# Last expert of a routed mixture: activations of all chunks kept, output halves finished one behind the other

## What was changed

In the last expert the high and low parts of all 8 chunks are kept, in the weight buffer that the expert before no longer needs, and raw gelu outputs use four buffers, two of them in `stage`. TensorE does layer 1 and the high matmuls of output half 0 chunk by chunk, then the eight low matmuls of half 0, signals `half_done`, and then all 24 matmuls of half 1. VectorE weighs and adds half 0 after `half_done` and half 1 after `l2_done` (`finish_last`). The batch numbers of the last group are loaded into registers five at a time, after the loops of the first and of the second expert, and no longer in the last group. An add waits for the add two before it instead of the one before; padding slots get alternate batch numbers so that neighbours differ. Nothing is taken out of the number of matmuls or of stored bytes.

```diff
@@ -181,6 +183,22 @@
         def w_of(i):
 
             return w_buf[i % 2]
+
+        def kept(part, j, n):
+
+            return w_of(E + 1)[:, part, j * KEEP:j * KEEP + n]
+
+        def chunk_of(j, n, keep):
+
+            if keep:
+                return kept(0, j, n), kept(1, j, n)
+            return g_hi[:, j % 2, 0:n], g_lo[:, j % 2, 0:n]
+
+        def raw_of(j, n, keep):
+
+            if keep and j % 4 >= 2:
+                return stage[:, j % 2, 0:n]
+            return g_f[:, j % 2, 0:n]
 
         def group_bounds(eng):
 
@@ -355,18 +373,20 @@
                     act.wait_ge(tanh_done, s + 1)
                     seed(buf)
 
-            def gelu_chunk(g, j, e, n, very_first=False):
+            def gelu_chunk(g, j, e, n, very_first=False, keep=False):
 
                 c = g * NCH + j
                 act.wait_ge(l1_done, c + 1)
                 if not very_first:
-                    act.wait_ge(glo_done, c - 1)
-                act.activation(g_f[:, j % 2, 0:n], hp[j % 2][:, 0:n], ACT.Gelu_apprx_tanh,
+                    act.wait_ge(glo_done, c - 3 if keep and j >= 2 else c - 1)
+                act.activation(raw_of(j, n, keep), hp[j % 2][:, 0:n], ACT.Gelu_apprx_tanh,
                                bias=par[:, S_B1 + e * NCH + j:S_B1 + e * NCH + j + 1]).then_inc(gelu_done, 1)
                 act.wait_ge(gelu_done, c + 1)
-                if not very_first:
+                if keep:
+                    act.wait_ge(l2_done, c - NCH + 1)
+                elif not very_first:
                     act.wait_ge(l2_done, c - 1)
-                act.activation(g_hi[:, j % 2, 0:n], g_f[:, j % 2, 0:n], ACT.Copy).then_inc(ghi_done, 1)
+                act.activation(chunk_of(j, n, keep)[0], raw_of(j, n, keep), ACT.Copy).then_inc(ghi_done, 1)
 
             def piece_high(n):
 
@@ -440,7 +460,9 @@
                                     piece_high((q + 2) * NP + m)
                     else:
                         for j in range(NCH):
-                            gelu_chunk(r + NG, j, e, n)
+                            if j == 2:
+                                act.wait_ge(piece_done, (q + 2) * NP)
+                            gelu_chunk(r + NG, j, e, n, keep=True)
 
         @block.vector
         def _(dve):
@@ -452,11 +474,11 @@
                 ins.then_inc(dve_math, 1)
                 dve.wait_ge(dve_math, count[0])
 
-            def split_lo(g, j, n):
+            def split_lo(g, j, n, keep=False):
                 c = g * NCH + j
+                hi, lo = chunk_of(j, n, keep)
                 dve.wait_ge(ghi_done, c + 1)
-                dve.tensor_tensor(g_lo[:, j % 2, 0:n], g_f[:, j % 2, 0:n], g_hi[:, j % 2, 0:n].bitcast(F32),
-                                  ALU.subtract).then_inc(glo_done, 1)
+                dve.tensor_tensor(lo, raw_of(j, n, keep), hi.bitcast(F32), ALU.subtract).then_inc(glo_done, 1)
 
             def piece_low(n):
 
@@ -655,7 +677,9 @@
             gate_slots()
             shared_out(NG - 2, yp)
             dve.wait_ge(list_mm, 1)
-            dve.tensor_copy(slot_b[0:1, WIDE:WIDE + NSLOT], lists[0:1, 0:NSLOT]).then_inc(batches_done, 1)
+            parity = con[0:1, C_IOTA:C_IOTA + 2].unsqueeze(1).to_broadcast([1, NSLOT // 2, 2])
+            dve.tensor_tensor(slot_b[0:1, WIDE:WIDE + NSLOT].rearrange("p (a n) -> p a n", n=2),
+                              lists[0:1, 0:NSLOT].rearrange("p (a n) -> p a n", n=2), parity, ALU.max).then_inc(batches_done, 1)
             dve.wait_ge(batches_done, 1)
             gather_first()
             gate_weights()
@@ -680,14 +704,22 @@
                 else:
                     dve.sem_inc(y_read, 1)
 
+            def order_add(done, s):
+
+                dve.wait_ge(add_done, done + (s if s < 2 else s - 1))
+
+            def batches(at, n):
+
+                return nc.values_load_multi_w_load_instructions(slot_b[0:1, bass.ds(at, n)], engines=(mybir.EngineType.DVE,), min_val=0, max_val=B - 1)[1]
+
             def add_slots(r, q, slots):
 
                 e, n = ORDER[q + 1], TOKS[ORDER[q + 1]]
-                bs = nc.values_load_multi_w_load_instructions(slot_b[0:1, bass.ds(r * WIDE + slots[0], len(slots))], engines=(mybir.EngineType.DVE,), min_val=0, max_val=B - 1)[1]
+                bs = batches(r * WIDE + slots[0], len(slots))
                 for s, b in zip(slots, bs):
                     if s == 0:
                         dve.wait_ge(y_read, r + NG)
-                    dve.wait_ge(add_done, r * WIDE + s + 1)
+                    order_add(r * WIDE + 1, s)
                     dst = tokens_of(acc, e, b)
                     dve.tensor_tensor(dst, dst, y_w[:, :, s * n:(s + 1) * n].rearrange("p k (a n) -> p k a n", a=RUNS[e][1]),
                                       ALU.add).then_inc(add_done, 1 if s < PER[q] - 1 else WIDE - s)
@@ -697,22 +729,25 @@
                 cuts = [0, 3, 6, 8, per] if q == E - 1 and per == WIDE else [min(2 * c, per) for c in range(NCH)]
                 return list(range(cuts[i], cuts[i + 1])) if i + 1 < len(cuts) else []
 
-            def add_prior(r, q, slots):
-
-                add_slots(r, q - 1, slots)
-
-            def batches(r, a, n):
-
-                return nc.values_load_multi_w_load_instructions(
-                    slot_b[0:1, bass.ds((r + 1) * WIDE + a, n)], engines=(mybir.EngineType.DVE,), min_val=0, max_val=B - 1)[1]
-
-            def add_last(r, e, bs):
-
-                n = TOKS[e]
-                dve.wait_ge(y_read, r + NG + 1)
+            def finish_last(r, q, bs):
+
+                e, n = ORDER[q + 1], TOKS[ORDER[q + 1]]
+                ws = slot_w[:, bass.ds(r * WIDE, WIDE)].unsqueeze(2).to_broadcast([P, WIDE, n])
+                dve.wait_ge(add_done, (r + 1) * WIDE + 1)
                 for k in range(K):
+                    if k == 0:
+                        dve.wait_ge(half_done, r + NG + 1)
+                    else:
+                        dve.wait_ge(l2_done, (r + NG + 1) * NCH)
+                    dve.scalar_tensor_tensor(
+                        out=y_w[:, k, 0:WIDE * n].rearrange("p (s n) -> p s n", n=n),
+                        in0=y_bank(r)[k][:, 0:WIDE * n].rearrange("p (s n) -> p s n", n=n),
+                        scalar=par[:, S_B2 + e * K + k:S_B2 + e * K + k + 1], in1=ws,
+                        op0=ALU.add, op1=ALU.mult).then_inc(yw_done, 1)
+                    dve.wait_ge(yw_done, r * K + k + 1)
                     for s in range(WIDE):
-                        dve.wait_ge(add_done, (r + 1 + k) * WIDE + s + 1)
+                        if s or k == 0:
+                            order_add((r + 1 + k) * WIDE + 1, s)
                         dst = tokens_of(acc[:, k:k + 1], e, bs[s])
                         src = y_w[:, k:k + 1, s * n:(s + 1) * n].rearrange("p k (a n) -> p k a n", a=RUNS[e][1])
                         dve.tensor_tensor(dst, dst, src, ALU.add).then_inc(add_done, 1)
@@ -728,47 +763,44 @@
             split_lo(NG, 1, n0)
             dve.wait_ge(weight_mm, 1)
             dve.tensor_copy(slot_w[:], lists[:, NSLOT:2 * NSLOT])
+            last_bs = []
             for q in range(E):
                 e = ORDER[q + 1]
                 n = PER[q] * TOKS[e]
+                keep = q == E - 1
                 with dve.Fori(sv[q], sv[q + 1]) as r:
 
-                    common = NCH - 2 if q == E - 1 else NCH
                     with dve.If(sv[q] < r):
-                        for j in range(2, common):
-                            split_lo(r + NG, j, n)
+                        for j in range(2, NCH):
+                            split_lo(r + NG, j, n, keep)
                             if slots_at(q, PER[q], j - 2):
                                 add_slots(r, q, slots_at(q, PER[q], j - 2))
                     with dve.Else():
-                        for j in range(2, common):
-                            split_lo(r + NG, j, n)
-                            if q == E - 1 and slots_at(q, PER[q - 1], j - 2):
-                                add_prior(r, q, slots_at(q, PER[q - 1], j - 2))
-                            elif q and j > 2 and slots_at(q, PER[q - 1], j - 3):
-                                add_prior(r, q, slots_at(q, PER[q - 1], j - 3))
+                        for j in range(2, NCH):
+                            split_lo(r + NG, j, n, keep)
+                            i = j - 2 if q == E - 1 else j - 3
+                            if q and i >= 0 and slots_at(q, PER[q - 1], i):
+                                add_slots(r, q - 1, slots_at(q, PER[q - 1], i))
+                            if q == E - 1 and j == NCH - 2:
+                                dve.wait_ge(add_done, (r + 1) * WIDE + 1)
+                                dve.sem_inc(head_ready, 1)
                             if q < E - 1:
                                 for m in (pieces_at(1) if j == 2 else []) + pieces_at(j):
                                     piece_low((q + 2) * NP + m)
-                        if q == E - 1:
```

(73 more changed lines are left out.)

## What the kernel has to compute

```python
def ugrnn(x, h):                       # x: [B=64, T=64, 256], h0: [64, 256]
    for t in range(64):                # a recurrence over time
        m = concat([x[:, t], h], -1) @ weight + bias
        c, g = tanh(m[:, 256:]), sigmoid(m[:, :256] + 1)
        h = g * h + (1 - g) * c; ys[:, t] = h
x = x + ys
gate = softmax((means_of(x) @ gate_w + gate_b) * (1 + scale) + shift)   # 4 experts, per batch
w_be = top 2 of gate, normalised
out = 0
for e in range(4):                     # routed experts, hidden 1024
    y = gelu(x @ ew1[e] + eb1[e]) @ ew2[e] + eb2[e]
    out += w_be[:, e] * mask[e] * y    # expert 1 and 2 leave out a third of the time steps
out += gelu(x @ sw1 + sb1) @ sw2 + sb2 # shared expert
return x + out
```

## Where the time went without the edit

| | |
|---|---|
| median of 3 runs | 675.02 us (675.02 to 675.72) |
| profiled execution | 675.07 us, its span 673.2 us |
| granted TensorE clock, mean | 0.986 of full speed |
| PE busy | 641.2 us (95%) |
| DVE busy | 413.9 us (61%) |
| ACT busy | 311.7 us (46%) |
| POOL busy | 256.1 us (38%) |
| PE in the last two of 40 slices of the span | 8 and 0 tenths |
| chain that ended last | PE 89%, DVE 4%, DVEq 2% |

### Profiler output for the unedited kernel

One profiled execution on the slowest core, in us unless ns is written; L12 is line 12 of the kernel. 1 busy time (PEld: TensorE's weight loads), 2 busy tenths in 40 slices (PEclk: granted clock), 3 DMA queues, 4 the chain that ended last, 5 costly groups with the idle time before them and its releaser, 6 DMA issues.

```text
span 673.2 us, 16856 instructions
## 1 busy us (share of the span) xinstructions
PE 641.2 (95%) x5708; PEld 550.4 (82%) x5708; DVE 413.9 (61%) x940; ACT 311.7 (46%) x521; POOL 256.1 (38%) x510
## 2 busy tenths in 40 slices
PE   7789999999999999999999999999999999999980
PEld 4678888888888888888778888888888999999970
DVE  5788866666656566677676554545457765555543
ACT  5445444334434343344556444454456755555530
POOL 1477754454545445333456123320333222333000
PEclk9999999999999999999999999999999999999995
DMA  7521100000000000000003000000003300000024
GB/s 263 195 65 51 61 2 2 0 0 0 0 0 0 0 0 0 1 2 1 1 1 124 1 0 0 0 0 0 0 1 107 98 0 0 0 0 0 0 83 168
DMA packets 7749, 20.71 MB, mean 31 GB/s; under 512 B 800, under 2 KB 1056, under 8 KB 7200
## 3 DMA queue, kind: packets, MB, share of 16 engines
q1 hardware_dynamic: 7424, 19.59, 8.3%
q10 hardware_dynamic: 288, 0.64, 0.3%
HBM read 16.03 MB, written 4.19 MB: 30 GB/s over the span
## 4 chain that ended last, share of the span: by engine, by line
PE 89%; DVE 4%; DVEq 2%; issue 1%; ACT 1%; DMA 1%; POOL 1%; SPq 0%; ACTq 0%
PE zy L775 54%; PE hp L775 35%; DMA acc<-in_x 1%; DVEq L706 1%; DVE acc L718 1%; DVEq L686 1%; DVE d_t L485 1%; ACT uc L352 1%; DVE d_t L483 0%; DVE acc L692 0%; DVE h_b L488 0%; DVE y_all L625 0%; POOL x_hl L255 0%; ACT g_hi L369 0%; DVEq L718 0%
## 5 line engine op out<-in xcount | busy, mean ns | idle before, releaser
L458 DVE TENSOR_TENSOR g_lo<-g_f,g_hi 128x512 fp32r<-128x512 f32 (+2 forms) x176 | 131.1, 745 | 124.1 <-ACT g_hi L369 118.6
L775 PE MATMUL zy<-g_hi,w_buf 128*128 128x512 f32 (+2 forms) x736 | 192.1, 383 | 0.0
L369 ACT ACTIVATE g_hi<-g_f 128x512 fp32r<-128x512 f32 (+2 forms) x184 | 112.9, 614 | 156.6 <-PE zy L775 156.5
L364 ACT ACTIVATE g_f<-hp,first 128x512 f32<-128x512 f32 (+2 forms) x184 | 123.3, 670 | 122.6 <-PE hp L775 117.4
L775 PE MATMUL hp<-shared_buf,w_buf 128*128 (+1 forms) x720 | 173.6, 376 | 0.4 <-issue 0.4
L775 PEld LDWEIGHTS zy<-g_hi,w_buf 128*128 128x128 f32 x736 | 135.3, 188 | 19.9
L775 PEld LDWEIGHTS hp<-shared_buf,w_buf 128*128 128x128 f32 x720 | 135.0, 188 | 19.9 <-issue 1.1
L775 PEld LDWEIGHTS zy<-h_b,y_all 128*128 128x128 bf16 x3072 | 93.7, 98 | 25.3 <-issue 14.8
L775 PE MATMUL zy<-g_lo,w_buf 128*128 128x512 f32 (+2 forms) x368 | 110.4, 381 | 0.0
L775 PE MATMUL zy<-h_b,y_all 128*128 128x64 bf16 x3072 | 102.3, 193 | 8.2 <-DVE h_b L488 7.7
L775 PE MATMUL hp<-x_hl,w_buf 128*128 (+1 forms) x384 | 103.3, 404 | 0.9 <-POOL x_hl L255 0.9
(11 more groups left out here) (118 smaller groups left out, 416.8 us busy)
## 6 DMA issues: line engine op xcount, KB each, us to landing
stage<-in_w_exp SPq DMA_DIRECT2D x40, 256.0 KB, 2.9
out_y<-acc SPq DMA_DIRECT2D x2, 1376.0 KB, 5.0
acc<-in_x SPq DMA_DIRECT2D x1, 2048.0 KB, 7.8
acc<-in_x SPq DMA_DIRECT2D x1, 1536.0 KB, 9.9
out_y<-acc SPq DMA_DIRECT2D x1, 1344.0 KB, 5.1
acc<-in_w SPq DMA_DIRECT2D x1, 512.0 KB, 4.6
acc<-in_x SPq DMA_DIRECT2D x1, 512.0 KB, 6.8
acc<-in_w ACTq DMA_DIRECT2D x1, 512.0 KB, 5.6
```

The lines of the kernel that those rows point to most:

```text
L364: act.activation(g_f[:, j % 2, 0:n], hp[j % 2][:, 0:n], ACT.Gelu_apprx_tanh, bias=par[:, S_B1 + e * NCH + j:S_B1 + e * NCH + j + 1]).then_ ...
L369: act.activation(g_hi[:, j % 2, 0:n], g_f[:, j % 2, 0:n], ACT.Copy).then_inc(ghi_done, 1)
L458: dve.tensor_tensor(g_lo[:, j % 2, 0:n], g_f[:, j % 2, 0:n], g_hi[:, j % 2, 0:n].bitcast(F32), ALU.subtract).then_inc(glo_done, 1)
L775: return pe.matmul(out_, lhsT=lhsT, rhs=rhs, start=start, stop=stop, skip_group_check=True)
```

## A guess before measuring

TensorE was taken to pace the kernel until its last matmul at 652.98, VectorE and the store the last 20 us. Terms: 675.0 - 10.6 + 2 + 1 + 1 = 668.4, stated as 668.0, range 664.0 to 671.8.

## Timing with the edit

Faster: a run takes 1.3% less time than it did.

The changed kernel takes 666.34 us (665.99 to 666.67, four executions), 8.7 us less than 675.02. The ratio is 0.9869, 95% interval 0.9852 to 0.9886. Its profiled execution took 666.58 us, span 664.7, mean granted clock 0.996.

The account below looks back on a forecast made before the run.

Parts of the forecast that it names:

- Loads out of the tail, 5.6 us: After TensorE's last matmul: taking the last batches' register loads from ahead of VectorE's weighing saves 5.6 us.
- The long load could be instruction fetch held up by the head store: 3.86 us load beside the head store: if held-up fetch, finish_last stalls in half the cases, 1 us mean, up to 5.
- First half's weighing and adds, 4.3 us, under the second half's matmuls: Last group: about 4.3 us of VectorE work goes under the second half's 24 matmuls, estimated at 4.6 us.
- TensorE about 2 us later, since half 0 needs every low part: Last group: last low part at about 650.5, then 4.6 us of half 1; TensorE ends near 655, 2 us later.
- Tighter pitch of the adds, 0.7 us: Last ten adds in the tail: pitch falls from 0.375 us to perhaps 0.3, saving 0.7 us.
- Loads at the boundaries, about 1 us: Ten loads moved to expert boundaries, where VectorE has little slack, cost about 1 us.
- The slow case that was put at 677: Boundary loads cost TensorE 3 us each, kept chunks 3 more in the last group, fetch stall 5: about 677 us.

## Afterwards

### Why the prediction was right

The change was forecast at 668.0 us with a range of 664.0 to 671.8; it measured 666.34, 8.7 us less than before (ratio 0.9869, interval 0.9852 to 0.9886).

The main cause is the place of the register loads for the last group's ten batch numbers. They stood between VectorE's last low part and the weighing, with the head store running beside them, so that weighing began 5.61 us after TensorE's last matmul. With those loads alone moved to the boundaries of earlier experts, weighing began 0.46 us after it and the kernel took 671.88 us, 3.3 less. With everything changed but the loads put back it took 671.43 us, 5.1 more than the full change. They are worth more in the full change, because the first half can be finished under the second half's matmuls only if VectorE is free then. The rest came in two steps: with the early loads and the looser waits of the adds the kernel took 668.92 us, another 3.0 less, and keeping the activations and finishing the halves in turn brought the last 2.6.

Point by point:

- *Loads out of the tail, 5.6 us.* Right: 5.2 us with the loads alone moved.
- *The long load could be instruction fetch held up by the head store, and would then recur at the new code, 1 us in the mean.* This was given as a chance, and it did not come. With the loads gone nothing stalled, though the store ran beside the same stretch. With the head store issued later (one execution) the kernel before had the load at 1.84 us instead of 3.86: the store adds 2.0 us, and the rest is the load's own. In the kernel before no instruction packet moved from 646.3 us until after that load, only packets of the store, which speaks against instruction fetch. What in the chip ties the load to the store was not tried. The load is also not all: one pair of a register operation and an assertion follows for each value, 0.275 us apart, 2.2 us for eight.
- *First half's weighing and adds, 4.3 us, under the second half's matmuls.* Right in kind: from the last matmul to the last add it takes 3.65 us in the full change, 7.26 with only loads and waits changed, so 3.6 us were hidden (the adds had become shorter).
- *TensorE about 2 us later, since half 0 needs every low part.* Right: the last low part ends at 650.68 us, and the last group lasts 1.7 us longer. The chain goes from that low part straight into 25 matmuls.
- *Tighter pitch of the adds, 0.7 us.* Undersized. The ten adds of half 0 took 2.3 us where they took 3.6, and the last ten behind the matmuls 2.7 instead of 3.8: 1.15 us. The pitch was set by the wait for the add just before (0.24 us of work, 0.375 from start to start), not by the sequencer. The Trainium skill, "VectorE: DVE Perf Modes", section "The DRAIN you can't avoid", has eight copies take the same time with a semaphore after each and with one after the last alone. The adds of 43 columns in these traces come out otherwise, 3.60 us for ten with a wait for the one just before and 2.3 with a wait for the one before that, and the measurement decides.
- *Loads at the boundaries, about 1 us.* Right in size: 1.24 us in the full change, none with the loads put back. But all of it lies at one boundary. At the first, where the same number of values is loaded, TensorE lost nothing (21.44 us to the next weighing, 21.45 before).

The sum of the terms was 668.4 us, rounded down to 668.0 without a reason given. The profiled execution took 666.58, 1.8 less than the sum. The stall that did not come is 1.0 of it. The tail behind the last matmul became 11.3 us shorter (20.2 to 8.9), not 10.6: 0.7. TensorE ended 2.9 us later, not 3.0: 0.1. The slow case that was put at 677 does not add up: with 3 us at each of two boundaries, 3 more in the last group and a stall of 5, the same sum gives 680.4.

### What to carry to other kernels

Look behind the last matmul for idle time marked "issue" or put down to a sequencer: register loads for dynamic addresses, and the checks behind them, are as real as compute there, and can be done where the engine has slack. Splitting the last output so that the first part is finished under the rest of the matmuls pays only if the finishing engine is free at that moment and the two stores do not run into each other. Where instructions write different places, waiting for the one before the last rather than the last takes the completion time out of the pitch.

### What the runs showed of the hardware

- A load of eight registers from SBUF on VectorE took 1.84 us (one execution); with a store of 1344 KB out of SBUF beside it, it took 3.86 us, in two kernels alike. A load of two took 0.52 to 0.56 us. A load of five took 0.63 us at one boundary and 1.19 at the next, in three kernels alike, so the number of values does not set the time by itself.
- Behind such a load each value took another 0.275 us of VectorE's sequencer, for a register operation and an assertion.
- VectorE's adds of 128x43 came every 0.37 us with a wait for the one just before (3.60 us for ten) and every 0.23 us with a wait for the one before that (2.3 us for ten).
- Two stores of 1376 KB issued 2.9 us apart ended 6.5 us after the last add, 4.1 us apart 5.3 us after it.
- TensorE, busy 2.62 of 4 us and then 1.14 of 2 us around its waits for late low parts, was granted 0.50 of full speed (1.2 GHz) in the 2 us that followed, in the run with the loads put back; in the full change, with gaps of 0.53 and 0.44 us, it stayed at 1.00 (2.4 GHz).
